# A product of constants behind every slot of a causal attention stream, and masks ahead of the scores

### What is the reference?

```python
q = jnp.einsum('bnsd,neod->bneso', sx, wq)
k = jnp.einsum('bnsd,nod->bnso', sx, wk)
v = jnp.einsum('bnsd,nod->bnso', sx, wv)
causal = jnp.where(jnp.tril(jnp.ones((s, s), bool)), 0.0, -jnp.inf).astype(x.dtype)
scores = jnp.einsum('bnesd,bntd->bnest', q, k) * d ** 0.5 + causal
att = jax.nn.softmax(scores, axis=-1)
qkv = jnp.einsum('bnest,bntd->bnesd', att, v)
```

### What does the change do?

A product of the identity's first 32 columns with the identity repeated three times (288 columns) is issued at the end of each of the 336 slots. It writes partitions 96 to 127 of PSUM bank 4, which nothing reads. And in a masked score unit the mask's product comes before the heads' products instead of after them.

```diff
+def fill(pe, ps, ident16, bank, n, columns=5):
+    for _ in range(n):
+        pe.matmul(ps[96:128, bank, 0:columns * Q], ident16[:, 0:32], wide(ident16[:, :].unsqueeze(1), [Q, columns, Q]),
+                  start=True, stop=True)
...
                         masked = k1 == Q * (t + 1)
+
+                        if masked:
+                            pe.matmul(dst[:, :, k1 - k0 - Q:k1 - k0], ident16[:, :], wide(mask16[:, :].unsqueeze(1), [Q, heads, Q]),
+                                      start=True, stop=False, skip_group_check=True)
                         for h in range(heads):
                             mm = pe.matmul(dst[:, h, :], qT[0:96, i % T, m0 + h, :], kT[0:96, b % 2, (m0 + h) // E, k0:k1],
-                                           start=True, stop=not masked, skip_group_check=True)
-                        if masked:
-                            mm = pe.matmul(dst[:, :, k1 - k0 - Q:k1 - k0], ident16[:, :], wide(mask16[:, :].unsqueeze(1), [Q, heads, Q]),
-                                           start=False, stop=True, skip_group_check=True)
+                                           start=not masked, stop=True, skip_group_check=True)
                         mm.then_inc(scored, 1)
...
                                 turn_max(*which)
+                        if 0 <= slot < N_STEPS:
+                            fill(pe, ps, ident16, 4, 1, 3)
```

### What did one profiled run look like?

How to read it: one execution, slowest core, us unless ns; L and a number is a source line. 1 busy time by engine, 2 the same in 40 slices (tenths; PEclk the granted TensorE clock), 3 DMA queues, 4 the chain that set the end, 5 groups by cost and what they waited for, 6 DMA issues and landing times. The chain is left out here.

```text
span 3201.4 us, 38911 instructions
## 1 busy us (share of the span) xinstructions
PE 2269.2 (71%) x14688; PEld 1499.2 (47%) x14688; DVE 1789.7 (56%) x3687; ACT 776.0 (24%) x1658; POOL 54.2 (2%) x164
## 2 busy tenths in 40 slices
PE   5666745855888889345447776994888887787857
PEld 5665623644444455333433333783233342374646
DVE  2233255455665662743454444555999989864356
ACT  1112220101454453000102222222322341131113
POOL 1000000000010000000000000000000000000000
PEclk9866565555787785555555555996555555585558
DMA  2000020000000000000000000002000000000000
GB/s 74 33 33 1 33 48 1 0 0 1 1 1 1 1 1 1 0 0 0 0 0 1 0 0 0 1 1 70 12 6 6 6 1 0 1 1 0 0 0 8
DMA packets 15342, 27.64 MB, mean 9 GB/s; under 512 B 7739, under 2 KB 13618, under 8 KB 14436
## 3 DMA queue, kind: packets, MB, share of 16 engines
q1 hardware_dynamic: 14675, 25.46, 3.1%
q0 software_dynamic: 512, 0.03, 0.0%
HBM read 22.54 MB, written 2.95 MB: 8 GB/s over the span
## 5 line engine op out<-in xcount | busy, mean ns | idle before, releaser
L1990 DVE TENSOR_REDUCE l2a_score<-ps 128x96 f32<-128x1536 f32 (+2 forms) x252 | 391.8, 1597 | 59.5 <-PE ps L1902 34.4
L1899 PE MATMUL ps<-l2a_moving,l2a_steady 60*128 60x512 bf16 x684 | 243.3, 613 | 57.2 <-ACT l2a_moving L2089 26.6
L1008 ACT ACTIVATE l0f_probs_t<-ps 96x384 f32<-96x384 f32 x336 | 159.4, 489 | 178.7 <-PE ps L936 118.1
L1093 DVE TENSOR_REDUCE l0f_neg_max<-ps 96x1 f32<-96x288 f32 (+4 forms) x240 | 129.2, 552 | 108.8 <-PE ps L916 100.9
L913 PE MATMUL ps<-l0f_kT,l0f_qT 96*96 96x288 bf16 (+4 forms) x448 | 147.8, 371 | 37.5 <-DVE l0f_neg_max L1093 17.7
L936 PE MATMUL ps<-l0f_qT,l0f_kT 99*96 99x384 bf16 x336 | 137.8, 419 | 10.8 <-DVE l0f_qT L1000 9.2
L913 PEld LDWEIGHTS ps<-l0f_kT,l0f_qT 96*96 96x96 bf16 x448 | 62.1, 151 | 113.7 <-DVE l0f_neg_max L1093 38.1
L1943 PEld LDWEIGHTS ps<-l2a_v,l2a_weightT 128*128 128x128 f32 (+3 forms) x400 | 93.4, 321 | 39.7 <-issue 32.5
L1943 PE MATMUL ps<-l2a_v,l2a_weightT 128*128 128x64 f32 (+3 forms) x400 | 109.7, 433 | 0.0
L1920 PE MATMUL ps<-pack_w,l2a_weight 128*128 128x128 f32 x200 | 62.3, 436 | 55.4 <-DVE l2a_weight L2007 47.6
L949 PE MATMUL ps<-l0f_probs_t,l0f_v 96*32 96x384 f32 x672 | 98.6, 670 | 0.6 <-ACT l0f_probs_t L1008 0.6
(11 more groups left out here) (619 smaller groups left out, 5028.5 us busy)
## 6 DMA issues: line engine op xcount, KB each, us to landing
fno_mixw<-in_fw_mix SPq DMA_DIRECT2D x4, 2304.0 KB, 7.8
txt_weights<-in_pack_up SPq DMA_DIRECT2D x2, 1294.0 KB, 11.8
l_parts<-l2p_split SPq DMA_DIRECT2D x8, 216.0 KB
l_loose_q<-l_parts SPq DMA_DIRECT2D x24, 72.0 KB, 2.5
l_loose<-l_parts SPq DMA_DIRECT2D x8, 216.0 KB
l_loose<-in_c_sum_moving SPq DMA_DIRECT2D x1, 936.0 KB
l_loose<-in_c_sum_moving SPq DMA_DIRECT2D x1, 864.0 KB
pack_w<-in_pack_w SPq DMA_DIRECT2D x1, 752.0 KB, 4.9
```

The lines of the kernel that those rows point to most:

```text
L1008: act.activation(probs_t[:, j % (2 * G), :, :], ps[0:Q, 4 + j % 2, 0:E * Q].rearrange("p (e n) -> p e n", e=E), ACT.Exp).then_inc(probs_re ...
L1093: dve.tensor_reduce(out, src, AX.X, ALU.max, negate=True).then_inc(reduced, 1)
L1899: mm = pe.matmul(dst, steady[rows_p, b % 2, 128 * t:128 * t + 128], moving[rows_p, b % 2, 512 * u:512 * u + 512], start=True, stop=(u < t))
L1990: dve.tensor_reduce(score[:, i % 3, R * u0:R * u1], src, AX.X, ALU.max).then_inc(reduced, 1)
```

### How fast was the old version?

| what | value |
|---|---|
| time, median of 3 (lowest, highest) | 3176.02 us (3169.77, 3183.59) |
| the profiled execution: its time, its span | 3203.24 us, 3201.4 us |
| busy in the span: TensorE, VectorE, ScalarE | 2269.2, 1789.7, 776.0 us |
| granted TensorE clock, mean of the span | 0.608 of full speed |
| the stream's first and last transposed scores start at | 794.0 and 1252.0 us |

### What was predicted before the run?

TensorE was taken to bound the 248 us at 1.2 GHz of the 460 us stage. A gain of 32 us from clock, less 18 and 5 us of cost, gave about -9 us net: 3167 us, 8 times in 10 between 3132 and 3212.

### Did it help?

Run time went up by 2.9%.

| what | before | after |
|---|---|---|
| median of 4 (lowest, highest) | 3179.81 us (3169.77, 3205.67) | 3315.53 us (3278.48, 3337.31) |
| profiled execution: its time, its span | 3203.24, 3201.4 us | 3302.84, 3301.0 us |
| the stream's stage in it | 460 us | 566 us |

The kernel became slower: the ratio is 1.029, with a 95% interval of 1.022 to 1.035. It compares fast executions alone (of the kernel after, those of 3278.48 and 3302.84 us), while the quotient of the medians of all is 1.043. All of the difference lies in the stage: outside it the profiled executions took 3201 - 460 = 2741 and 3301 - 566 = 2735 us.

The account below looks back on a forecast made before the run.

Parts of the forecast that it names:

- The price of a product: In the stage, a 288-column product holds the next off by 0.27 us at 1.2 GHz, 0.16 us at 2.4 GHz.
- the sum: Cost of 336 products: 45 us plus perhaps 5 at unchanged clocks; 18 plus 5 us with the low part shrunk.
- What waits hide: Behind waits such as 1.08 and 0.76 us an added product costs nothing; perhaps 5 us in the 2.4 GHz half.
- the 2.4 GHz half: Slots of the stage at clock 1.0, where the wait moves to chains through VectorE and ScalarE; cost perhaps 5 us.
- The clock: More products in the stage's waits may keep the clock up; each microsecond turned from 0.5 to 1.0 returns about 0.2 us.
- The low part: The stage's time at 1.2 GHz, about 54% or 248 us, expected to shrink to about 90 us, returning 32 us.
- The premise: The clock fell to 0.5 right behind two waits in the stage; more products there may keep it up.
- The masks: Moving the masks first is neutral: same products, one now at the other end of its group.
- The other side: Clock unchanged, TensorE pays 45 us or more where it bounds: 3215 us; slower by over 0.5% had chance 0.30.

### Why was the prediction wrong?

The prediction was 3167 us, 8 times in 10 between 3132 and 3212; measured were 3315.53 us, ratio 1.029.

**The main cause.** Each of the 336 added products is 32 columns wide and stands alone between products that are 96 wide. It costs TensorE 0.36 us at 2.4 GHz and 0.51 us at 1.2 GHz, where its 288 columns alone take 0.12 and 0.24. That is 146 us of TensorE in a stage of 460 us that had only 56 us without a matmul in flight; 41 of them were filled, and the stage grew by 106 us. In the trace after, the stationary operands of the added product and of its successor are loaded only when these start, 0.23 us apart; a product of its predecessor's width has its load 0.16 us ahead. Two kinds of runs bear it out. With the change's own narrow products put four in a row behind other narrow products, so that no change of width was added, each took 0.15 us and the kernel 3198.61 us. With 336 products of 288 columns right ahead of each slot's scores, the kernel took 3161.28 us with a stationary operand 96 wide, and 3356.13 us in the quickest of four executions with one 32 wide. These distances between kernels hold a difference of clock beside the price.

**The price of a product, mis-sized.** This is the step that failed. The prediction took 0.27 us at 1.2 GHz and 0.16 us at 2.4 GHz, read from products of 288 columns between neighbours of their own shape. Measured were 0.51 and 0.36. With the clocks as they were, the sum charged 45 + 5 = 50 us for the products, and 23 us with the clock that it expected; the stage grew by 106. The trace before did show what a change of shape adds. Timeline of TensorE in the kernel before, at 1.2 GHz, where L949 is the narrow product with the values:

```profile
1219.85 0.52 PE L936 MATMUL ps<-l0f_qT,l0f_kT 99*96 99x384 bf16 x1
1220.30 1.51 PE L949 MATMUL ps<-l0f_probs_t,l0f_v 96*32 96x384 f32 x8
...
1224.39 0.53 PE L936 MATMUL ps<-l0f_qT,l0f_kT 99*96 99x384 bf16 x1
1224.71 0.53 PE L939 MATMUL ps<-mask_t,ident 96*96 96x384 bf16 x1
```

The same 384 columns hold a wide product off 0.32 us and a narrow one 0.45. This 0.13 us was to be had before the change was timed. The Trainium skill, page "TensorEngine Tiling (Array Packing)", section "Key Properties", says that a change of tiling mode, not just of the tile, drains the engine. The trace agrees, if 32 columns' width is another mode than 96: it shows 0.10 to 0.13 us ahead of the narrow product and about 0.11 behind it, and 0.15 us for each of four in a row.

**What waits hide.** The prediction let all but 5 us of the 2.4 GHz half vanish in waits. 62 us of products stood there, and over the whole stage 41 us of waits went. A product behind every slot fills few long waits; in the 1.2 GHz half there were hardly any.

**The clock.** The low part was to shrink from 248 to about 90 us and return 32 us. It grew: a mean of 0.68 over 566 us is 0.64 x 566 = 362 us at 1.2 GHz. The premise, that more products keep the clock up, was half right. Once at 2.4 GHz the clock now stayed there for up to 77 us, at most 20 before, so narrow products did keep it up. But once at 1.2 GHz it did not come back for a long time, 203 us of the stage's start, of which a stretch of 140 us had matmuls in flight for 137. What this did to the other work was small: 154 of the 336 slots' scores started at 1.2 GHz before and 165 after, and TensorE's 147 us more are matched by the 146 of the added products. Some 20 us of it may still be clock, as 45% of the other work's columns ran at 1.2 GHz before and 54% after (an estimate from the two traces). With 336 products 96 wide the clock did what the change was meant to do: a mean of 0.90 over a stage of 423 us is 85 us at 1.2 GHz, and the kernel took 3161.28 us.

The Trainium skill, page "TensorE: Matmul & The Clock Gate", section "What's actually happening", says that activity releases the throttle. The wide products agree with it (0.90 for 0.73). With narrow ones in the same place TensorE had a matmul in flight for 676 of 687 us and yet stayed at 1.2 GHz for all but 7 of them in the profiled execution. Why narrow products hold the clock down stays open.

**The masks.** That their order is neutral was right: alone it took 3193.11 us beside 3188.45 before, ratio 1.002 (0.998 to 1.006).

**The other side.** The strongest way to a slower kernel was given as 3215 us, with the clock unchanged and 45 us or more paid; its own sum, 3176 + 45, is 3221. It was the right kind of loss, TensorE paying where it bounds, at less than half of the stage's 106 us, since it used the same price of one product and left the 2.4 GHz half out.

### What carries over to other kernels?

Cost an added matmul by the distance of starts of a neighbour pair with the same change of width, not by its columns: here a lone product of 32 columns' width among wide ones cost 0.36 to 0.51 us for 0.12 to 0.24 us of columns. If a product is only there to keep TensorE at work, give it the shape of its neighbours, or put it beside others of its own shape; the wide form of this change was slightly faster than the kernel before (ratio 0.992), the narrow one slower (1.029). And cutting a narrow product's length did not save it here: 96 columns instead of 288 left the kernel at 3325.85 us.

### What did the runs show of the hardware?

- A lone narrow product (a stationary operand 32 columns wide among products 96 wide) has a fixed cost beside its columns. With 96 columns it was 0.27 us of 0.35 at 1.2 GHz; with 288, 0.27 of 0.51.
- Its stationary operand, and that of the wide product behind it, were loaded only as the product started (1007.35 and 1007.58 us), while a neighbour of unchanged width had its load 0.16 us ahead.
- The mean granted clock of one stage with the same useful work went from 0.50 to 0.90 in the profiled executions, by what constants were multiplied in it and where. It was 0.73 and 0.80 in two without any. 0.50 and 0.90 belong to kernels that differ in nothing but the width of one stationary operand, 32 and 96 columns, with what it writes. In the slower of them TensorE had matmuls in flight for 676 of 687 us.
- Narrow products of 96 columns went with a lower clock (0.59) than those of 288 (0.68), so that a third of the columns was no quicker. Wide ones of 96 columns gave 0.75, where the kernel before had 0.73.
